# Second attention of a gated two-layer decoder: probabilities stationary, context rows moving, attended rows turned through the ring

### Which function is being tuned?

```python
def _L1_xattn_ref(x, W_qkv, W_o, beta_q, beta_k, gate, log_tau, K_mem, V_mem, clip_k):
    Q = (x @ W_qkv.T)[..., :D]
    coef = (alpha * beta_q + (1.0 - alpha) * beta_k) * scale * tau
    scores = coef * jnp.einsum('bsd,bnd->bsn', Q, K_mem)
    thr = jax.lax.top_k(scores, clip_k)[0][..., -1:]          # clip_k = 54
    scores = jnp.where(scores < thr, -jnp.inf, scores)
    att = jax.nn.softmax(scores, axis=-1)
    return jnp.einsum('bsn,bnd->bsd', att, V_mem) @ W_o.T
...
x = x + jnp.tanh(g_xattn[1]) * _L1_xattn_ref(_layernorm(x), ..., ctx_2048, ctx_2048, 54)
```

### What does the change do?

The turned probabilities of a chunk (128 by 100) become stationary and the chunk's 256 context columns move, so that the attended rows come out with rows on partitions. ScalarE copies them to a new tile, TensorE turns them in two transposes through the ring, and ScalarE copies them out into the tile that the projection reads. The projection moves behind the turn of the queries. The ring takes one more group for each sample, and the loops of TensorE's ring and of ScalarE run one step longer.

```diff
+                ATT = sb("ATT", [P, D])
...
-                    for t in range(-2, B + 1):
+                    for t in range(-2, B + 2):
                         if 0 <= t - 1 < B:
                             for n in range(TG):
                                 place["p", t - 1, n] = len(place)
+                        if 0 <= t - 2 < B:
+                            place["a", t - 2, 0] = len(place)
...
-                        for i in range(4 * part, 4 * part + 4):
-                            k, c = i // MC, i % MC
-                            last = pe.matmul(OB[:, k * S:(k + 1) * S], CR[b % NCR][:, c, k * P:(k + 1) * P], PT[:, c, :], start=c == 0, stop=c == MC - 1)
+                        for c in (2 * part, 2 * part + 1):
+                            last = pe.matmul(OB[0:S, 0:D], PT[:, c, :], CR[b % NCR][:, c, :], start=c == 0, stop=c == MC - 1)
                         if part == 5:
                             last.then_inc(pv_done, 1)
 
+                    def turn_attended(b):
+                        pe.wait_ge(out_ready, b + 1)
+                        out_ = take_ring("a", b)
+                        for k in range(KD):
+                            last = pe.transpose(out_[:, k * S:(k + 1) * S], ATT[0:S, k * P:(k + 1) * P], ident[0:S, 0:S])
+                        last.then_inc(ring_full, 1)
+
                     def project(b):
-                        pe.wait_ge(out_ready, b + 1)
+                        pe.wait_ge(ring_free, filled("a", b))
                         pe.wait_ge(updated, b)
...
                         if 0 <= t - 2:
-                            project(t - 2)
+                            turn_attended(t - 2)
                         if 0 <= t and t + 2 < B:
                             turn_queries(t + 2)
+                        if 0 <= t - 2:
+                            project(t - 2)
...
-                    for t in range(-2, B + 1):
+                    for t in range(-2, B + 2):
...
+                        if 0 <= t - 2 < B:
+                            if t >= 3:
+                                act.wait_ge(proj_full, t - 2)
+                            empty("a", t - 2, 0, OT[:], KD * S)
...
                             act.wait_ge(pv_done, t)
-                            act.activation(OT[:], OB[:, 0:KD * S].rearrange("p (k s) -> p k s", k=KD), ACT.Copy).then_inc(out_ready, 1)
+                            if t >= 2:
+                                act.wait_ge(ring_full, filled("a", t - 2))
+                            act.copy(ATT[0:S, :], OB[0:S, 0:D]).then_inc(out_ready, 1)
```

### What did one profiled run look like?

The page is one execution under the profiler, slowest core; times in us unless marked ns, Lnnn a source line. Parts: engine busy times, 40 slices in busy tenths (PEclk is TensorE's granted clock), DMA queues, the critical chain, the costliest instruction groups (busy, mean ns, idle before and its releaser), DMA issues. The chain is left out here.

```text
span 1522.9 us, 26575 instructions
## 1 busy us (share of the span) xinstructions
PE 1384.5 (91%) x8114; PEld 1112.2 (73%) x8114; DVE 914.9 (60%) x3102; ACT 690.9 (45%) x1477; POOL 402.7 (26%) x422
## 2 busy tenths in 40 slices
PE   4999947889896999999967899999999999869998
PEld 2666637888894777777744677878778778659997
DVE  3555534555462462443224888888888888836665
ACT  1444424444442445444424456555555555425553
POOL 3000024555452000000035445344454431120000
PEclk9999969999998999999987899999999999979999
DMA  5433233333335433443333233343333332000001
GB/s 140 132 98 100 70 118 104 84 93 106 92 104 171 135 109 100 143 148 110 111 114 123 67 123 125 103 139 111 105 140 106 127 113 79 1 2 12 22 23 33
DMA packets 101166, 149.93 MB, mean 98 GB/s; under 512 B 17385, under 2 KB 88666, under 8 KB 96922
## 3 DMA queue, kind: packets, MB, share of 16 engines
q1 hardware_dynamic: 84506, 120.97, 25.2%
q0 software_dynamic: 16512, 27.14, 6.3%
HBM read 111.08 MB, written 36.92 MB: 97 GB/s over the span
## 5 line engine op out<-in xcount | busy, mean ns | idle before, releaser
L1271 POOL DMA_INDIRECT a1c_GY<-rows_y,POS x128 | 144.9, 1132 | 206.7 <-POOLq L2215 169.9
L1358 PE MATMUL a1c_O<-a1c_PT,a1c_CR 128*128 128x100 f32 x1536 | 198.4, 274 | 0.0
L1358 PEld LDWEIGHTS a1c_O<-a1c_PT,a1c_CR 128*128 128x128 f32 x1536 | 187.5, 193 | 0.9 <-ACT a1c_PT L1398 0.8
L1316 PE MATMUL a1c_S<-a1c_T,a1c_Q 128*100 128x482 f32 (+1 forms) x384 | 164.9, 579 | 1.8 <-ACT a1c_Q L1398 1.0
L2316 PE MATMUL e_GU<-WG,e_XT 128*128 x460 | 158.1, 467 | 0.6 <-issue 0.5
L1398 ACT ACTIVATE a1c_T<-a1c_ring 128x512 f32<-128x512 f32 x192 | 113.5, 598 | 91.6 <-PE a1c_ring L1340 90.9
L2472 DVE TENSOR_TENSOR e_HS<-e_HS,e_GU 128x176 f32<-128x176 f32 x115 | 38.9, 338 | 174.3 <-ACT e_HS L2384 174.3
L1340 PE MATMUL a1c_ring<-ident,a1c_CR 128*128 128x128 f32 x768 | 118.9, 282 | 23.7 <-ACT a1c_T L1398 10.2
L1283 POOL TENSOR_SCALAR a1c_sure<-a1c_left,a1c_fin,gains 100x1 f32<-100x1 f32 x32 | 61.1, 1911 | 268.4 <-DVE a1c_fin L1546 268.4
L1807 POOL DMA_INDIRECT rows_x<-m_XROW,POS x96 | 98.2, 1023 | 92.6 <-DVE m_XROW L2108 65.2
L1316 PEld LDWEIGHTS a1c_S<-a1c_T,a1c_Q 128*100 128x100 f32 x384 | 62.2, 169 | 80.2 <-issue 77.7
(11 more groups left out here) (340 smaller groups left out, 3192.2 us busy)
## 6 DMA issues: line engine op xcount, KB each, us to landing
a1c_CR<-in_ctx_dram SPq DMA_DIRECT2D x32, 1408.0 KB
p_CR<-in_ctx_dram SPq DMA_DIRECT2D x128, 128.0 KB, 2.1
e_XR<-rows_x SPq DMA_DIRECT2D x115, 136.0 KB, 2.1
rows_y<-e_YO SPq DMA_DIRECT2D x115, 128.0 KB, 1.7
a1c_CR<-_ffn_expert_gate_up_dram SPq DMA_DIRECT2D x16, 352.0 KB
out_dram<-XN SPq DMA_DIRECT2D x16, 200.0 KB
a1c_CR<-n_L_ffn_expert_down_dram SPq DMA_DIRECT2D x16, 176.0 KB, 4.4
rows_x<-a1c_CR SPq DMA_DIRECT2D x1, 2176.0 KB, 10.1
```

The source lines that it names most:

```text
L1271: pool.indirect_dma_start(GY[b % FLY][0:S, k, :], None, rows_y, bass.IndirectOffsetOnAxis(POS[0:S, b * TOP_EXPERTS + k:b * TOP_EXPERTS + k ...
L1316: last = pe.matmul(SP[n][0:S, 0:w], Q[:, k, :], T[:, k, c0:c0 + w], start=k == 0, stop=k == KD - 1)
L1358: last = pe.matmul(OB[:, k * S:(k + 1) * S], CR[b % NCR][:, c, k * P:(k + 1) * P], PT[:, c, :], start=c == 0, stop=c == MC - 1)
```

### What were the times without the change?

| What | Value |
|---|---|
| time, median of 3 runs | 1519.57 us (1515.55 to 1526.39) |
| profiled execution | 1524.7 us, span 1522.9 us |
| TensorE (PE) busy | 1384.5 us, 91% of the span |
| VectorE (DVE) busy | 914.9 us, 60% |
| ScalarE (ACT) busy | 690.9 us, 45% |
| GpSimd (POOL) busy | 402.7 us, 26% |
| weighing, products (L1358) | 1536 instructions, 198.4 us, mean 274 ns |
| weighing, weight loads (L1358) | 1536 instructions, 187.5 us, mean 193 ns |
| granted TensorE clock, mean | 0.96 |

### What was expected?

The prediction took TensorE, all but always busy in the second attention, as the bound. It added 0.7 us for each of 28 samples, 20 us, and 1 us at the stage's end: 1540 us, range 1520 to 1558.

### Did it help?

Run time went up by 1.6%.

The kernel takes 1545.18 us (median of four runs, 1543.66 to 1546.30) against 1520.99 us of the kernel before: a ratio of 1.0158, 95% interval 1.012 to 1.0197, some 24 us slower. The profiled execution has a span of 1544.6 us.

A forecast was written before the change was run, and what follows sets the result against it.

The forecast's parts named there:

- The exchange of operands itself brings nothing: Second attention's weighing: no gain expected, fewer loads paid for by columns streamed; 5.2 us before, 5.2 to 5.5 us after.
- The added turn and copy lie on TensorE's path and delay the context's turns: Second attention: ring slot and copy-out delay the context's turns by 1.4 us; 0.7 us kept per sample, 20 us over 28.
- VectorE isn't the limit, since it already waits for ScalarE's copies: Second attention: VectorE already waits 2.1 us a sample on ScalarE's copies of scores, so it isn't the limit.
- The strongest way to the other side: Second attention: 0.7 us TensorE slack, or wide products under 0.2 us, absorbs the wait: 1518 us; within 1% had chance 0.34.
- TensorE is all but always busy: Second attention: TensorE is nearly always busy, a sample takes about 16 us, and what is added lies on its path.
- 1 us at the end of the stage: End of the second attention stage: the longer chain stands open there and costs 1 us.

### Why the prediction came out as it did

The main cause: the attended rows' way through the ring stood where ScalarE was three copies behind, so that TensorE waited three times in a sample (0.28, 0.23 and 0.36 us), and the sample's rhythm grew from 16.01 to 16.76 us. The whole change with that turn moved between two blocks of scores, where ScalarE was idle, and the projection back behind the turned probabilities took 1522.99 us against 1545.18 us as made and 1521 us before; the wide products alone took 1522.23 us, and the added path alone with the narrow products 1548.80 us.

- *The exchange of operands itself brings nothing* held. 24 instructions with 256 moving columns start 0.215 us apart, 48 with 100 columns 0.109 us apart; a part of the weighing went from 0.87 to 0.86 us. Half the instructions, the same time. The forecast's 0.23 us for one wide product was read off a row that held 0.06 us of waiting; 24 take 5.16 us.
- *The added turn and copy lie on TensorE's path and delay the context's turns* held, and so did the order of the events. From the turned probabilities to the first context turn it was 2.35 us before and 3.18 us after, with waits of 0.28, 0.23 and 0.36 us in it. The forecast had the context's turns 1.4 us late, some 0.6 us of it given back as ScalarE follows TensorE more closely, and kept 0.7 us a sample. ScalarE's first copy of the probabilities did move from 1.29 to 0.66 us behind TensorE's turn of them, 0.63 us closer; the context's turns came 0.83 us late, and the rhythm grew by 0.75 us. Over 28 samples 20 us were forecast and 21.8 us came.
- *VectorE isn't the limit, since it already waits for ScalarE's copies* holds for the kernel after, where that wait grew to 2.85 us a sample, and was wrong for the kernel before. VectorE waited 2.1 us a sample for the copies of scores, those stood behind the exponentials, and the exponentials waited 2.8 us for VectorE's negated maximum. A wait that an engine itself causes is no slack: the four pieces, 0.19, 1.40, 1.50 and 12.92 us, make up the 16.01 us. With half of the weighing left out, 2.6 us of TensorE's work a sample, twenty samples still took 320.24 us, 16.01 each, and the kernel 1512.3 us. TensorE alone would have run at 15.71 us, as it did in two samples at the start of the stage in the kernel before (turned probabilities at 867.66, 883.38, 899.09) and in two at its end (1283.73, 1299.44, 1315.15), so 0.30 us of the added 1.05 us was absorbed. That the sum came out close all the same is owed to the rows it counted from, not to its view of the limit: in the steady samples of before, TensorE's slack already stood as waits, 2.35 us from the turned probabilities to the first context turn against 2.07 us in the fast ones (883.38 to 885.45).
- *The strongest way to the other side*, that VectorE and ScalarE set the rhythm with about 0.7 us of slack on TensorE, so that the new wait is absorbed, had the owner of the rhythm right and the slack too large: it was 0.30 us.
- *TensorE is all but always busy*, and so what is added on its path costs time, gave no proof that TensorE set the rhythm: it was busy for 99.8 of 100 us before, and with half of the weighing gone still for 87 to 89, at the same rhythm. The Trainium skill, Perfetto Trace Analysis, section Identifying the Most-Contended Engine, says that the busy share of matmuls is not a good measure of how close a kernel is to the roofline, since pipelined instructions look smaller in the trace, and names the share of weight loads and that of the useful operations instead. This trace agrees that the busy share misleads: the kernel as made reads 98.1 us of 100, though 0.87 us of each 16.76 are waits, since the modelled ends run over them. The instructions look longer here than the time they hold the engine (a narrow product 274 ns on the mean, 109 ns from start to start). The share of weight loads was no guide to the time either: with the wide products alone it fell from 79 to 69 us of 100 (1000 to 1100 us) while the kernel's time stayed.
- *1 us at the end of the stage* was mis-sized: 5.2 us. There no context turns are left to stand between, and the last two samples show the longer chain.

TensorE at the end of the stage, before and after, and the granted clock (the column behind the five engines' busy times, before the DMA share) in two stretches after:

```profile
1327.17 2.26 PE L1324 MATMUL a1c_ring<-ident,a1c_PR 100*128 100x100 f32 x12 [4.41 <-DVE a1c_PR L1591]
1330.93 5.72 PE L1358 MATMUL a1c_O<-a1c_PT,a1c_CR 128*128 128x100 f32 x48
1336.49 1.20 PE L1324 MATMUL a1c_ring<-ident,a1c_PR 100*128 100x100 f32 x12
```

```profile
1343.60 2.26 PE L1327 MATMUL a1c_ring<-ident,a1c_PR 100*128 100x100 f32 x12 [3.50 <-DVE a1c_PR L1608]
1346.33 0.57 PE L1368 MATMUL a1c_ring<-ident,a1c_ATT 100*128 100x100 f32 x2 [0.46 <-ACT a1c_PT L1409]
1347.38 2.03 PE L1375 MATMUL a1c_P<-AW,a1c_OT 128*100 128x256 f32 x4 [0.49 <-ACT a1c_OT L1409]
1349.20 7.28 PE L1360 MATMUL a1c_O<-a1c_CR,a1c_PT 128*100 128x256 f32 x24
1356.31 1.20 PE L1327 MATMUL a1c_ring<-ident,a1c_PR 100*128 100x100 f32 x12
```

```profile
1349.20:1353.00 3.80, 3.80 (x10) 2.61 (x9) 3.38 (x11) 0.00 (x0) 0.48 (x1) 0.50 0.00 0
1353.00:1356.30 3.30, 3.30 (x16) 2.52 (x15) 1.35 (x3) 0.00 (x0) 1.60 (x2) 0.98 0.00 0
```

From one sample's turned probabilities to the next it was 9.3 us before and 12.7 us after. 1.84 us of the difference lie ahead of the weighing (3.76 against 5.60 us), with the waits of 0.46 and 0.49 us. 1.55 us lie in the weighing, which ran 5.56 us before and 7.11 us after, since more of it fell to the lower clock level (1.2 GHz, 0.50). In both kernels that level was granted after TensorE had waited for VectorE, 4.41 us before and 3.50 us after; the full level was back 4.4 us behind the start of the turned probabilities before (1.00 from 1331.60 to 1336.50), and 9.4 us behind it after, with the two waits in between. The last sample adds 1.83 us more. In the kernel with the turn moved ahead the end takes 33.2 us, against 32.1 before and 37.4 as made; what of this the clock's level gave and what the order gave was not tried apart.

### What carries over to other kernels?

When an operand is exchanged between stationary and moving, count start-to-start time, not instructions: fewer loads and more columns can cancel. Then look where the turn that the new layout needs is put: a hand-over between two engines costs little where the receiving engine idles, and its whole queue where it is behind. Before calling a busy engine the limit, add up the rounds that close without it; if one adds up to the rhythm, the waits inside it are no slack.

### What did the runs show that was not expected?

The work that stood between two hand-overs was itself a cover: with the projection taken from its place behind the turned probabilities and put into the weighing, the queries' and the context's turns waited 0.27 and 0.23 us, and the kernel took 1535.41 us, although its projection no longer waited at all. And with half of the weighing left out of the kernel before, whose TensorE had read 99.8% busy, 2.6 us less of its work a sample gained 9 us in the whole kernel.
